# PV of a group at four ticks in a row, into a bank of a four-bank ring

**Trace summary.** How to read it: one execution, slowest core, us unless ns; L and a number is a source line. 1 busy time by engine, 2 the same in 40 slices (tenths; PEclk the granted TensorE clock), 3 DMA queues, 4 the chain that set the end, 5 groups by cost and what they waited for, 6 DMA issues and landing times.

```text
span 587.0 us, 13806 instructions
## 1 busy us (share of the span) xinstructions
PE 465.6 (79%) x4736; PEld 287.9 (49%) x4736; DVE 352.2 (60%) x900; ACT 320.5 (55%) x693; POOL 256.6 (44%) x371
## 2 busy tenths in 40 slices
PE   3377888888888888888788698678896799999930
PEld 1134334444444444444344253236685588888930
DVE  3476766878878787887888588433353532222216
ACT  3136676576676676676676466455452355555520
POOL 5753231243543543643544423506547344444520
PEclk9999999999999999999999899889899699999985
DMA  2523142242242242242143201236763496666539
GB/s 71 116 62 84 39 129 78 65 118 82 75 131 83 69 135 83 64 134 91 59 112 92 66 26 55 77 114 198 238 215 117 133 281 187 210 211 182 163 114 327
DMA packets 54070, 71.69 MB, mean 122 GB/s; under 512 B 11890, under 2 KB 39705, under 8 KB 54001
## 3 DMA queue, kind: packets, MB, share of 16 engines
q1 hardware_dynamic: 48336, 59.48, 34.2%
q0 software_dynamic: 4512, 8.70, 4.5%
q10 hardware_dynamic: 1152, 2.62, 1.3%
HBM read 36.49 MB, written 20.94 MB: 98 GB/s over the span
## 4 chain that ended last, share of the span: by engine, by line
PE 60%; DVE 11%; ACT 9%; issue 7%; DMA 5%; another core or an unknown queue 4%; POOL 2%; SPq 1%; ACTq 0%; POOLq 0%; DVEq 0%
PE acc_bank L725 11%; PE acc_bank L797 10%; PE scores L788 10%; PE banks L706 7%; ACT probs L854 7%; DVE row_max L981 6%; PE banks L711 5%; PE banks L651 3%; PE scores L687 3%; PE scores L682 3%; DMA y_in<-y_dram 2%; PE banks L638 2%; PE banks L752 1%; DVE xn L936 1%
## 5 line engine op out<-in xcount | busy, mean ns | idle before, releaser
L981 DVE TENSOR_REDUCE row_max<-scores 128x2 f32<-128x1024 f32 (+2 forms) x192 | 197.3, 1041 | 70.7 <-PE scores L687 62.1
L854 ACT ACTIVATE probs<-banks 128x512 f32<-128x512 f32 (+2 forms) x384 | 181.5, 528 | 102.3 <-PE banks L711 99.9
L884 ACT ACTIVATE hidden<-scores,w_in 128x256 f32<-128x256 f32 (+1 forms) x156 | 63.2, 455 | 80.2 <-PE acc_bank L797 27.5
L1326 POOL DMA_INDIRECT y_dram<-y,z_in x71 | 69.9, 984 | 71.5 <-DVE y L1165 55.8
L706 PE MATMUL banks<-causal_back,select 64*128 64x128 bf16 (+1 forms) x768 | 62.7, 239 | 47.4 <-ACT probs L854 43.8
L725 PE MATMUL acc_bank<-probs,v 128*32 128x512 f32 (+3 forms) x1024 | 98.7, 460 | 1.1 <-issue 0.4
L706 PEld LDWEIGHTS banks<-causal_back,select 64*128 64x128 bf16 x768 | 25.0, 94 | 122.4 <-ACT probs L854 75.8
L1287 POOL DMA_INDIRECT z_dram<-z,pos x64 | 62.9, 983 | 47.2 <-DVE pos L1073 29.0
L797 PE MATMUL acc_bank<-hidden,w_in 128*128 128x256 f32 (+1 forms) x312 | 72.3, 373 | 7.2 <-issue 4.2
L682 PE MATMUL scores<-causal,select 64*128 64x128 bf16 (+1 forms) x768 | 62.7, 239 | 12.5 <-DMA stack_k<-parts 7.4
L788 PE MATMUL scores<-hdnT,w_in 128*128 128x256 f32 (+1 forms) x312 | 70.9, 372 | 1.4 <-ACT hdnT L877 0.7
(11 more groups left out here) (172 smaller groups left out, 537.4 us busy)
## 6 DMA issues: line engine op xcount, KB each, us to landing
w_in<-in_wpack SPq DMA_DIRECT2D x39, 516.0 KB
o_dram<-oT SPq DMA_DIRECT2D x32, 256.0 KB
stack_k<-parts SPq DMA_DIRECT2D x47, 128.0 KB, 2.4
stack_q<-parts SPq DMA_DIRECT2D x45, 128.0 KB
z_in<-z_dram SPq DMA_DIRECT2D x32, 132.0 KB
xt<-in_x SPq DMA_DIRECT2D x8, 256.0 KB, 3.6
onT<-o_dram SPq DMA_DIRECT2D x8, 256.0 KB
o_inv<-inv_dram SPq DMA_DIRECT2D x8, 256.0 KB
```

Source lines behind the costliest of these rows:

```text
L854: act.activation(probs_of(n), columns(n), ACT.Exp, scale=SCALE).then_inc(s_exp, 1)
L884: act.activation(hidden[:, i % 2, k, 0:rows_of(i)], half(scores[:, k, :], i), ACT.Gelu_apprx_tanh, bias=aux(i, 2 + k))\
L981: dve.tensor_reduce(largest, used, AX.X, ALU.max).then_inc(s_max, 1)
L1326: pool.indirect_dma_start(out=y_dram[:, :], out_offset=bass.IndirectOffsetOnAxis(ap=z_in[:, i % Z_RING, n, ID:ID + 1].bitcast(U32), axis=0 ...
```

**Timings so far.**

| | before |
|---|---|
| median of 3 runs | 590.68 us (590.53 to 591.44) |
| profiled execution: time, span | 589.06 us, 587.0 us |
| TensorE busy | 465.6 us, 79% |
| VectorE busy | 352.2 us, 60% |
| ScalarE busy | 320.5 us, 55% |
| GpSimd busy | 256.6 us, 44% |
| from 60 to 320 us: TensorE, VectorE, ScalarE busy | 221.7, 205.5, 173.6 of 260 us |
| idle time of TensorE before L706, all and behind ScalarE's exponentials | 47.4 us, 43.8 us |

**Computes.**

```python
qkv = x @ W_qkv.T + b_qkv                       # x: layer-normed, [8, 512, 128]
logits = jnp.einsum('bthc,bshc->bhts', q, k) * scale
attn = jax.nn.softmax(jnp.where(causal, logits, -inf), axis=-1)
output = jnp.einsum('bhts,bshc->bthc', attn, v) # this product is "PV"
x = x + output @ W_proj.T + b_proj
xf = layernorm(x)
top_vals, top_idx = jax.lax.top_k(xf @ Wg, 2)   # softmax of the two, times alpha[e]: comb
for e in range(8):
    a = gelu((layernorm(xf) * ln_w[e] + ln_b[e]) @ fc1_w[e] + fc1_b[e])
    out = out + (a @ fc2_w[e] + fc2_b[e]) * comb[:, e:e + 1]
x = x + out
```

**Change tried.** PV of a group now stands at four ticks in a row, 11 to 14 ticks after the group's first unit of the second pass, in the order of the key blocks, with the copy-out at the tick after. Its bank is no longer one apart: the ring has four banks and PV of a group takes one of them, as do the units of the second pass and the small products. The bank is chosen as the one that an estimate of the holding times frees first, in place of the next in turn. The probabilities of two groups are kept (24 buffers for 12), so the exponentials of a group wait for the PV two groups back. In the expert stage `fc2` uses bank 2 of the ring.

```diff
-PV_ORDER = tuple(sorted(range(len(ROW_END)), key=lambda row: ROW_END[row]))
-PV_LAG = 4
+PV_LAG = 11
+ROWS = len(ROW_END)
+HELD = {"pass2": 3, "pv": ROWS + 2}
+HELD_MISC = 2.5
-RING = 3
-P_RING = 12
+RING = 4
+P_RING = 2 * UNITS
...
-        at(n + LAG + UNITS + PV_LAG, "pv_out", g)
-        at(n + LAG + UNITS + PV_LAG, "o_store", g)
+        at(n + LAG + PV_LAG + ROWS, "pv_out", g)
+        at(n + LAG + PV_LAG + ROWS, "o_store", g)
...
-        pg, pu = divmod(n - LAG - PV_LAG, UNITS)
-        if 0 <= pg < G and pu in ROW_END:
-            add(("pv", pg, ROW_END.index(pu)))
-        add(*extra.pop(n, []))
+        pg, row = divmod(n - LAG - PV_LAG, UNITS)
+        if 0 <= pg < G and row < ROWS:
+            add(("pv", pg, row), tick=n)
+        add(*extra.pop(n, []), tick=n)
...
-    ring = [s for s in schedule if s[0] == "pass2" or s[0] in MISC]
+    ring = [s for s in schedule if s[0] == "pass2" or s[0] == "pv" and s[2] == 0 or s[0] in MISC]
+    free_from = [0] * RING
     for i, s in enumerate(ring):
-        bank_of[s] = i % RING if i <= last_pass2 else RING - 1
+        bank_of[s] = min(range(RING), key=lambda bank: free_from[bank]) if i <= last_pass2 else RING - 1
+        free_from[bank_of[s]] = tick_of[s] + HELD.get(s[0], HELD_MISC)
...
-        acc_bank = ctx.enter_context(nc.psum_tensor("acc_bank", [P, 512], F32))
+        def acc(g):
+            return banks[:, bank_of[("pv", g, 0)], :]
...
                 if row == 0:
-                    wait(pe, s_pvout, g)
+                    wait_bank(pe, ("pv", g, 0))
...
-                if g > 0:
-                    wait(act, s_pv, NT * (g - 1) + PV_ORDER.index(NT - w // P) + 1)
+                if g > 1:
+                    wait(act, s_pv, ROWS * (g - 2) + NT - w // P + 1)
                 act.activation(probs_of(n), columns(n), ACT.Exp, scale=SCALE).then_inc(s_exp, 1)
...
             def turn_z(i):
                 if i == 0:
                     wait(pe, s_exp, G * UNITS)
+                    wait(pe, s_pvout, G)
...
             def fc2(i):
-                if i == 0:
-                    wait(pe, s_pvout, G)
```

More of the change, by code:

```diff
@@ L147, in build @@
     MISC = ("xnT", "q", "k", "v", "bias", "maxT", "proj", "zT", "gate", "rank")
-    schedule, unread = [], []
+    schedule, unread, tick_of = [], [], {}
     def read_misc():
@@ L152, in read_misc, with add @@
             schedule.append(("read", unread.pop()))
-    def add(*stages):
+    def add(*stages, tick=0):
         for s in stages:
+            tick_of[s] = tick
             if s[0] in MISC:
@@ L174, in build @@
         if 0 <= n - LAG < G * UNITS and (n - LAG) % HALVES == 0:
-            add(*(("pass2", n - LAG + t) for t in range(HALVES)))
-        pg, pu = divmod(n - LAG - PV_LAG, UNITS)
-        if 0 <= pg < G and pu in ROW_END:
-            add(("pv", pg, ROW_END.index(pu)))
-        add(*extra.pop(n, []))
+            add(*(("pass2", n - LAG + t) for t in range(HALVES)), tick=n)
+        pg, row = divmod(n - LAG - PV_LAG, UNITS)
+        if 0 <= pg < G and row < ROWS:
+            add(("pv", pg, row), tick=n)
+        add(*extra.pop(n, []), tick=n)
     rest = sorted(extra.items())
@@ L451, in probs_of @@
             _, u, w, heads = unit_of(n)
-            return probs[:, u, 0:len(heads) * w].rearrange("p (h w) -> p h w", w=w)
+            return probs[:, n % P_RING, 0:len(heads) * w].rearrange("p (h w) -> p h w", w=w)
         def wait_bank(eng, stage):
@@ L458, in wait_bank @@
                 wait(eng, s_exp, before[1] + 1)
+            elif before and before[0] == "pv":
+                wait(eng, s_pvout, before[1] + 1)
             elif before:
@@ L724, in pv @@
                     p = probs_of(g * UNITS + u)[:, h - UNIT[u][1][0], :]
-                    mm = pe.matmul(acc_bank[32 * h:32 * h + 32, row * P:T], v1[:, b % 2, row, HPG * hg + h, :],
-                                   p, start=(row == 0), stop=(row == PV_ORDER[-1]), tile_position=(0, 32 * h))
+                    mm = pe.matmul(acc(g)[32 * h:32 * h + 32, row * P:T], v1[:, b % 2, row, HPG * hg + h, :],
+                                   p, start=(row == 0), stop=(row == ROWS - 1), tile_position=(0, 32 * h))
                 mm.then_inc(s_pv, 1)
@@ L796, in fc2 @@
                     wait(pe, s_gelu, NK * i + k + 1)
-                    mm = pe.matmul(half(acc_bank[:, :], i), weights(i)[:, F + k * C:F + k * C + C], hidden[:, i % 2, k, 0:rows_of(i)],
+                    mm = pe.matmul(half(banks[:, 2, :], i), weights(i)[:, F + k * C:F + k * C + C], hidden[:, i % 2, k, 0:rows_of(i)],
                                    start=k == 0, stop=k == NK - 1)
@@ L858, in pv_out @@
                 wait(act, s_ostore[g % 2], 16 * (g // 2))
-                act.activation(oT[:, g % 2, :], acc_bank[:, :], ACT.Copy).then_inc(s_pvout, 1)
+                act.activation(oT[:, g % 2, :], acc(g), ACT.Copy).then_inc(s_pvout, 1)
             def put_v(b):
@@ L1158, in fc2 @@
                 wait(dve, s_ty, i - 1)
-                dve.tensor_scalar(yT[:, i % 2, 0:rows_of(i)], half(acc_bank[:, :], i), aux(i, 6), None, ALU.add).then_inc(s_yT, 1)
+                dve.tensor_scalar(yT[:, i % 2, 0:rows_of(i)], half(banks[:, 2, :], i), aux(i, 6), None, ALU.add).then_inc(s_yT, 1)
             def turn_y(i):
```

**Outcome.** Run time went up by 1.4%.

| | before | after |
|---|---|---|
| median of 10 runs each | 591.39 us (590.13 to 594.91) | 600.46 us (595.31 to 605.14) |
| ratio after to before | | 1.0144, 95% interval 1.0105 to 1.0182 |
| profiled execution: time, span | 589.06 us, 587.0 us | 596.39 us, 594.3 us |
| TensorE busy | 465.6 us | 471.2 us |
| copy-out of group 1, of group 21, of group 31 begins at | 66.9, 285.6, 396.6 us | 63.8, 291.1, 406.5 us |

The kernel became slower by 1.4%; the forecast was 575 us. The ratio compares fast runs alone and so leaves out the changed kernel's slow run of 605.14 us. The copy-outs of PV, one a group, serve as a clock. The early ones begin 3 us sooner than before (the copy now stands a tick sooner, about 0.9 us at 10.93 us for 12 ticks; the rest was not traced), and the last begins 10 us later: between group 1 and group 21 a group takes 11.36 us in place of 10.93.

The account below looks back on a forecast made before the run. The prediction took TensorE to set the pace in attention, losing time at the second score pass to exponentials freeing banks. It summed 590.7 - 22 + 6 = 575 us, between 565 and 592, with chances 0.73 faster, 0.09 same, 0.18 slower.

Parts of the forecast that it names:

- the order: Attention ticks without PV: with PVs crowded they run as fast as the maxima allow, costing 0.2 us a group, 6 us.
- The fourth bank of the ring: Second score pass in attention: one more bank wins half of the 43.8 us wait for exponentials, 22 us.
- The engine loses its time waiting for the exponentials to free a bank, and half of the 43.8 us is won.: TensorE at the second score pass: it waits 43.8 us over the run for exponentials to free banks; 22 us won.
- the bank count: Ring in attention: PV holds one bank four ticks and its copy; pairs have four banks some seven ticks of twelve, else three.
- The PVs in a row cover the exponentials in their ticks.: Attention ticks with three banks for pairs: all four PVs, 3.0 us of tensor work a group, cover the exponentials.
- The maxima on VectorE limit the ticks without PV.: Ticks without PV run at 1.04 us each, as the maxima allow, on VectorE busy 7 to 8 tenths; 6 us lost.
- The strongest way to the other side: Attention: PVs in a row starve ScalarE and VectorE, bank waits return plus 0.4 us a group, about 603 us; slower 0.18.
- The expert stage follows on the end of attention and is unchanged.: Expert stage after attention: it starts when attention ends and its own time does not change.

**Why the prediction was wrong.**

The forecast was 575 us, faster by 2.7%; measured were 600.46 us, slower by 1.4%. Two steps of the forecast failed. The main cause of the measured outcome is the order, which was taken for nearly free (6 us). Four PVs in four ticks in a row, with PV's own bank and the ring of three left as they were, take 613.86 us against 596.39, ratio 1.0315. The fourth bank of the ring gives back only part of that, and it gives back so little because PV's bank is handed on to the second pass at the tick after the copy-out, a cost that the forecast put at nothing: with that bank held a tick longer in the estimate and nothing else changed, the kernel takes 593.63 us, ratio 0.994 in place of 1.0144. In per cent of the kernel before, as differences of the ratios: order +3.15, fourth bank with the longer hold -3.75, the early handing on +2.0; that makes the +1.4 measured. Beside the forecast's terms, on its 590.7 us, this is about 19 us in place of 6 for the order, 22 us won by the bank, as forecast, and 12 us that stood nowhere. That the 22 us agree is in part luck: they were measured on top of the order in a row, where the waits ahead of the second pass had risen from 47.4 to 57.8 us, and together with the new choice of banks by the estimate. Four banks with the PVs apart were not run, so what the fourth bank is worth without the crowding stays open.

Point by point:

- "The engine loses its time waiting for the exponentials to free a bank, and half of the 43.8 us is won." The wait did go, and further than that: 3.0 us are left of 43.8. But 33.8 us came in its place, in the same instruction, for the copy-out. The step that failed here is the bank count. It said that PV holds a bank for four ticks "and its copy" and then gave the ticks without PV four banks. But the pair right behind the copy-out takes PV's bank for its first unit in nearly every group (29 of 32, worked out from the kernel's own list of stages). So TensorE, in whose order that pair stands behind only one step of scores and a small transpose after the last PV, has to wait until ScalarE has done two exponentials (1.08 us) and the copy (0.60 us). In the kernel before, the PV bank's next user was the next group's PV, several ticks later, and the copy was never waited for.
- "The PVs in a row cover the exponentials in their ticks." True, but they had covered them elsewhere before. In the kernel before, the four PVs of a group stand in four of the six gaps between its pairs, one in each; in a row they stand in three, one of which holds two, and three gaps in a row have none. One PV (0.4 to 1.1 us) between two pairs goes far to cover two exponentials of 0.53 us; where PVs are crowded ScalarE idles (1.1 us ahead of each pair), and in the gaps without PV TensorE stops for it. The forecast charged 0.2 us a group for this, 6 us; with the order alone it measured 17.5 us, 0.55 us for each of 32 groups. With one PV at every second tick, and the same start, bank and buffers, that cost is gone (592.55 us, ratio 0.9951), and with all four in one tick, the last of the four, it is larger (624.81 us, ratio 1.0504). That ladder shows the crowding, and not the late start or the doubled probabilities, to be the cost.
- "The maxima on VectorE limit the ticks without PV." Not the cost of the order: with the order alone TensorE's wait for row maxima was 5.9 us, against 4.8 before, while its waits ahead of the second pass rose by 10.4 us. With the fourth bank the wait for row maxima rose to 13.4 us.
- "The strongest way to the other side: the PVs starve the other two engines and the bank waits come back, about 603 us." This came nearest, but its number in part by luck. What it had wrong is the name of the wait: in the changed kernel the second pass waits behind the copy-out, and the bank waits behind exponentials come back in full (50.6 us) only with PV's own bank and the ring of three, where the order costs more than this rival said, 613.86 us.
- "The expert stage follows on the end of attention and is unchanged." Nearly: its first `fc1` matmul began 10.5 us late and its last 6.9 us late.

In the profiled executions of the two kernels TensorE's waits for exponentials, the copy-out and row maxima together rise only from 48.6 to 50.2 us (43.8 and 4.8; then 33.8, 13.4 and 3.0), while TensorE's busy time rises by 5.6 us for the same matmuls. Part of that is clock: from 163 to 173 us, after a wait of 1.93 us for the copy-out, the granted clock averages 0.83, between full and half (2.4 and 1.2 GHz), and the same groups of matmuls take 0.64 us there in place of 0.38. The row of that stretch, behind that of the kernel before from 60 to 320 us (length, busy times of TensorE, its weight loads, VectorE, ScalarE and GpSimd, clock, DMA share, GB/s):

```profile
60.00:320.00 260.00, 221.70 (x2924) 113.56 (x2920) 205.50 (x489) 173.63 (x366) 108.20 (x174) 1.00 0.31 90
...
163.00:173.00 10.00, 8.07 (x99) 4.54 (x99) 7.21 (x17) 7.02 (x15) 4.70 (x7) 0.83 0.40 114
```

From 60 to 320 us the changed kernel has four such stretches, each within a microsecond of the end of a 1.93 us wait, and the kernel before has none. But two other waits of 1.94 us were followed by none, and with the copy-out put first in its tick, which cut these waits to 1.41 us, two such stretches stood at other times. How much of the 2.0% of the early handing on is waiting and how much is clock stays open.

On the ring, the Trainium skill, "Perfetto Trace Analysis", section "Optimizing Tensor Performance" (Matmuls), says that independent groups of matmuls should rotate through different PSUM banks, so that the evacuation of one (its copying out) overlaps the next. The trace agrees, and shows what it turned on here: with four banks in rotation the overlap was lost in each group where the next user got the bank still being evacuated (24.6 us of waits from 60 to 320 us), and it was there with the same four banks when it got another (3.8 us).

**What to carry to other kernels.**

A long matmul is worth more as cover between two dependent steps than as work to be got out of the way: before moving such pieces together, count what each gap is left with. When a bank joins a shared ring, look up who takes it next, and how many instructions of the copying engine stand between the last write and that taker; one tick more in the estimate of the holding time was worth 2.0% here, some 12 us. And a wait that vanishes from the profile proves no gain: look whether the same instruction now waits for something else.

**What the runs showed of the hardware.**

The clock can fall right behind a short stop of TensorE amid otherwise dense work. In the changed kernel, from 60 to 320 us, the granted clock went from full to half (2.4 to 1.2 GHz) within a microsecond of the end of four of six stops of 1.93 to 1.94 us, for about 3.4 us each time, and after none of the 17 stops of 0.76 us. The length of the stop does not decide alone: with the copy-out put first in its tick, none of six stops of 1.41 us was followed by half clock, but two of the 17 stops of 0.76 us were. One of the two, with four matmuls of one shape at half clock and then at full clock again:

```profile
175.55 0.28 PE L715 MATMUL banks<-causal_back,select 64*128 64x128 bf16 x4 [0.76 <-ACT oT L867]
...
176.25 0.64 PE L696 MATMUL scores<-stack_k,stack_q 64*128 64x256 bf16 x4
...
179.34 0.39 PE L691 MATMUL scores<-causal,select 64*128 64x256 bf16 x4
```

What sets the fall off stays open. The Trainium skill, "TensorE: Matmul & The Clock Gate", section "A second HAM failure mode: psum-queue depth-cycling", describes a kernel whose clock swings because TensorE often idles for a moment while it cycles through banks. The kernel before, with 61 waits of 0.5 us on average for its banks from 60 to 320 us, kept full clock there (1.00), so frequent short stops brought no such swing in it.
